# Layer 2 of a two-layer graph network: G as the stationary side, 8-bit adjacency as the moving side, four row blocks at once

**Profiler page.** The page is one execution under the profiler, slowest core; times in us unless marked ns, Lnnn a source line. Parts: engine busy times, 40 slices in busy tenths (PEclk is TensorE's granted clock), DMA queues, the critical chain, the costliest instruction groups (busy, mean ns, idle before and its releaser), DMA issues.

```text
span 1025.9 us, 17499 instructions
## 1 busy us (share of the span) xinstructions
PE 982.4 (96%) x5192; PEld 521.2 (51%) x5192; DVE 768.9 (75%) x1994; ACT 616.2 (60%) x792; POOL 160.6 (16%) x495
## 2 busy tenths in 40 slices
PE   5996999999999999999999999999799999999994
PEld 3752555555555555555555555555455555555552
DVE  1767798988988889889897898888875555555554
ACT  3566788888787878887888888788551101001010
POOL 1001121222213212232123121321220000000000
PEclk9998999999999999999999999999999999999997
DMA  5258999988999899889998899989864342433200
GB/s 194 83 171 199 246 226 206 238 226 222 242 205 257 226 203 242 215 236 234 206 253 218 214 241 212 260 218 205 189 127 67 88 98 61 98 74 80 56 20 18
DMA packets 357873, 181.52 MB, mean 177 GB/s; under 512 B 334546, under 2 KB 347604, under 8 KB 347604
## 3 DMA queue, kind: packets, MB, share of 16 engines
q1 hardware_dynamic: 357844, 181.17, 72.4%
HBM read 76.29 MB, written 20.97 MB: 95 GB/s over the span
## 4 chain that ended last, share of the span: by engine, by line
PE 91%; DVE 2%; issue 2%; ACT 2%; SPq 1%; DMA 1%; POOL 0%; ACTq 0%; DVEq 0%; POOLq 0%
PE s_E L418 31%; PE s_O L478 22%; PE s_O L431 20%; PE s_O L433 10%; PE s_E L472 3%; PE s_E L360 2%; SPq L307 1%; PE s_O L368 1%; PE s_E L368 1%; PE s_E L348 1%; DVE s_junk L779 1%; PE s_E L464 1%; ACT s_negs L627 1%; ACT s_U L635 1%; DMA s_PT<-s_X 0%
## 5 line engine op out<-in xcount | busy, mean ns | idle before, releaser
L418 PE MATMUL s_E<-s_hT,s_hI 128*128 128x512 f16 x1536 | 338.5, 381 | 9.3 <-DVE s_piecemax L837 9.3
L431 PE MATMUL s_O<-s_sup,s_PT 128*128 128x512 f16 x1024 | 336.2, 381 | 2.3 <-DMA s_PT<-s_X 2.3
L433 PE MATMUL s_O<-s_sup,s_PT 128*128 128x256 f16 x1024 | 280.1, 274 | 0.0
L418 PEld LDWEIGHTS s_E<-s_hT,s_hI 128*128 128x128 f16 x1536 | 150.4, 98 | 189.0 <-DVE s_piecemax L837 8.3
L478 PE MATMUL s_O<-s_hT,s_M 128*128 128x512 f16 x1024 | 231.3, 380 | 0.0
L651 ACT ACTIVATE s_M<-s_M,s_negmax 128x1024 f32<-128x1024 f32 x128 | 145.5, 1137 | 58.4 <-DVE s_negmax L844 58.4
L779 DVE SCALAR_TENSOR_TENSOR s_junk<-s_A 128x1024 f16<-128x1024 f32 x128 | 163.8, 1280 | 0.0
L431 PEld LDWEIGHTS s_O<-s_sup,s_PT 128*128 128x128 f16 x1024 | 100.2, 98 | 124.2 <-issue 4.0
L478 PEld LDWEIGHTS s_O<-s_hT,s_M 128*128 128x128 fp8e4 x1024 | 100.0, 98 | 111.0
L837 DVE CUSTOM_DVE_ANT_0 s_M<-s_E,s_negs 128x1024 f32<-128x1024 f32 x128 | 156.3, 1222 | 0.0
L661 ACT ACTIVATE s_M<-s_M 128x1024 f16<-128x1024 f32 x96 | 101.5, 1057 | 65.2 <-DVE s_M L849 57.2
(11 more groups left out here) (118 smaller groups left out, 737.1 us busy)
## 6 DMA issues: line engine op xcount, KB each, us to landing
s_A<-in_adj_dram SPq DMA_DIRECT2D x64, 1024.0 KB, 5.2
adj<-s_U SPq DMA_DIRECT2D x16, 1024.0 KB, 8.2
s_PT<-in_x_dram SPq DMA_DIRECT2D x8, 512.0 KB, 3.5
s_x<-in_x_dram SPq DMA_DIRECT2D x1, 4096.0 KB, 16.7
out_dram<-s_A SPq DMA_DIRECT2D x32, 128.0 KB, 1.7
s_PT<-s_M SPq DMA_TRANSPOSE x96, 4.6
s_PT<-s_X SPq DMA_TRANSPOSE x32, 4.4
s_PT<-in_L_gnn_edge_w_dram SPq DMA_DIRECT2D x1, 256.0 KB
```

Source lines behind the costliest of these rows:

```text
L418: last = nc.tensor.matmul(E[w % NE][:, half * CH:(half + 1) * CH], hI[:, b, s, k, :], hT[:, m, k, col:col + CH], start=(n == 0), stop=(n = ...
L431: nc.tensor.matmul(O[b][:, :], PT[:, w, t * P:(t + 1) * P], sup[:, j, :], start=(j == 0), stop=False)
L433: last = nc.tensor.matmul(O[b][:, 0:D], PT[:, w, PC + t * P:PC + (t + 1) * P], sup[:, j, 0:D], start=False, stop=(j == NB - 1))
```

**Old kernel.**

| what | value |
|---|---|
| median of 3 runs | 1026.51 us (1026.32 to 1028.6) |
| profiled execution: own time, span | 1027.71 us, 1025.9 us |
| busy share PE / DVE / ACT / POOL | 96% / 75% / 60% / 16% |
| layer 2 on TensorE | from about 760 us to the end of the span |
| last aggregation matmul of layer 2 | at about 1009.5 us, 16 us before the end |
| idle of TensorE from 730 us on, all waits | 8.3 us (4.0 + 2.3 + 1.5 + 0.5) |
| store of one row block, issue to landing | 1.7 us (median of 32) |
| store of a byte pair, issue to landing | 8.2 us (median of 16) |
| VectorE scalar_tensor_tensor with 128x1024 to f16 (L849) | 1229 ns |

**Computes.**

```python
def layer2(H, adj, W, b):
    A = adj + eye(4096)
    deg = sum(A, axis=0)
    d = deg ** (-0.5)
    A = d[:, None] * A * d[None, :]
    Hm = A @ H
    return tanh(Hm @ W.T + b)

x = layernorm(x + gat(x, adj, ...))
x = layernorm(x + layer2(x, adj, L1_W, L1_b))
```

**Modification.** The two sides of the layer-2 aggregation are swapped: 128x128 of G (high or low half, one of two column halves) is stationary, and 512 columns of adjacency bytes (two pairs of blocks) move. One group of four blocks is 32 x 4 matmuls of 512 columns and its result is already transposed; high and low half add up in PSUM. ScalarE and VectorE split the result into two f16 parts, and the linear is six f16 matmuls of 256 columns (three terms) for each block, put at steps 6, 12, 18 and 24 of the next group's 32; step 6 first waits until VectorE has split the group before. The self loop is added to the byte adjacency in layer 1 (`add_diagonal`), and the byte store waits for that. The reloads are now two at once, at the end of a group, and the order of reloads and row stores on SyncE is new. The last group is taken as two pairs with 256 moving columns, and its last two blocks are normalised together.

```diff
-        hm = A[:, 0, 0:D]
-        hmT = A[:, 0, D:2 * D].rearrange("p (k n) -> p k n", k=KD)
-        th = A[:, 0, 2 * D:3 * D]
+        AT8 = M.rearrange("p b n -> p (b n)").bitcast(F8).rearrange("p (a n) -> p a n", a=AB)
+        hm16 = A[:, 0, :].bitcast(F16).rearrange("p (b s k n) -> p b s k n", b=2, s=2, k=KD)
+        hm16_rows = hm16.rearrange("p b s k (c r l) -> p b s k c l r", c=2, l=2)
+        th = A[:, 1, 2 * D:4 * D].rearrange("p (b d) -> p b d", b=2)
...
-        HT_BANK, LIN_BANK = E[0][:, 0:CH], E[0][:, CH:PC]
+        DEG_BANK = E[0][:, 0:CH]
+        HB = [[E6[:, (2 * b + k) * CH:(2 * b + k + 1) * CH] for k in range(KD)] for b in range(2)]
+        LIN = [E[2][:, b * CH:b * CH + D] for b in range(2)]
...
-                sp.wait_ge(u_ready, 2 * (i + 1))
+                sp.wait_ge(diag_added, i + 1)
...
-            with sp.Fori(0, NB - 4 * AB + 1, 2 * AB) as j0:
-                for k in range(2 * AB):
-                    j = j0 + k
-                    if k % 2:
-                        sp.wait_ge(ag_done, j + 1)
-                        sp.sem_inc(sp_passed, 1)
-                        load_transposed(k // 2, adj8[bass.ds(j0 * (P // 2) + (AB + k // 2) * P, P), :])
-                    store_row(j, k % 2, out_rows[bass.ds(j, 1)].rearrange("a p d -> (a p) d"))
-            for j in range(NB - 2 * AB, NB):
+            def reload(g, c, source):
+                sp.wait_ge(ag_done, g + 1)
+                sp.sem_inc(sp_passed, 1)
+                load_transposed(c, source)
+
+            for g in range(2):
+                for c in range(2):
+                    reload(g, 2 * g + c, pair_rows(AB + 2 * g + c))
+            for j in range(4):
+                store_row(j, j % 2, out_rows[j])
+            with sp.Fori(1, NQ - 4, 2) as g0:
+                for q in range(2):
+                    for c in range(2):
+                        reload(g0 + q + 1, 2 * q + c, adj8[bass.ds((g0 + q + 1) * 2 * P + (AB + c) * P, P), :])
+                    for j in range(4):
+                        store_row(4 * (g0 + q) + j, j % 2,
+                                  out_rows[bass.ds(4 * (g0 + q) + j, 1)].rearrange("a p d -> (a p) d"))
+            for j in range(NB - 4 * 3, NB):
                 store_row(j, j % 2, out_rows[j])
...
-            def hm_transpose(j):
-                pe.wait_ge(hm_ready, j + 1)
+            def linear(j, c):
+
+                if not (isinstance(j, int) and j < 2):
+                    pe.wait_ge(lin_biased, j - 1)
+                for n, (k, s, m) in enumerate((k, s, m) for k in range(KD) for s, m in ((0, 0), (0, 1), (1, 2))):
+                    last = nc.tensor.matmul(LIN[c % 2], hm16_rows[:, c // 4, s, k, c % 4 // 2, c % 2, :],
+                                            w16[:, m, k, :], start=(n == 0), stop=(n == 3 * KD - 1))
+                last.then_inc(lin_ready, 1)
+
+            def aggregate_tile(b, jj):
+
                 for k in range(KD):
-                    last = nc.tensor.transpose(HT_BANK[:, k * P:(k + 1) * P], hm[:, k * P:(k + 1) * P], ident[:, :])
-                last.then_inc(hmt_ready, 1)
-
-            def hm_linear(j, first=False):
-                pe.wait_ge(hmt_copied, j + 1)
-                if not first:
-                    pe.wait_ge(lin_biased, j)
-                for k in range(KD):
-                    last = nc.tensor.matmul(LIN_BANK[:, 0:D], hmT[:, k, :], w1T[:, k, :],
-                                            start=(k == 0), stop=(k == KD - 1))
-                last.then_inc(lin_ready, 1)
-
-            def aggregate_tile(c, jj):
-
-                return nc.tensor.matmul(O[c % 2][:, :], AT8[:, c // 2, jj * P:(jj + 1) * P, c % 2], G[:, jj, :],
-                                        start=(jj == 0), stop=(jj == NB - 1))
-
-            def aggregate(j, c, between):
-
-                if c % 2 == 0:
-                    pe.wait_ge(at_loaded[c // 2], 2 * (j - c) + 16)
-                pe.wait_ge(o2_read, j - 1)
-                pe.sem_inc(ag_passed, 1)
+                    for s in range(2):
+                        last = nc.tensor.matmul(
+                            HB[b][k], G[:, jj, s * D + k * P:s * D + (k + 1) * P],
+                            AT8[:, 2 * b:2 * b + 2, jj * 2 * P:(jj + 1) * 2 * P],
+                            start=(jj == 0 and s == 0), stop=(jj == NB - 1 and s == 1))
+                return last
+
+            def aggregate(g, b, early=False):
+
+                for c in range(2):
+                    pe.wait_ge(at_loaded[2 * b + c], 8 * (g - b) + 16)
+                if not early:
+                    pe.wait_ge(hb_split, 2 * (g - 1))
+                    pe.sem_inc(ag_passed, 1)
                 for jj in range(NB):
-                    last = aggregate_tile(c, jj)
-                    for at, i, first in between:
-                        if jj == at:
-                            hm_transpose(i)
-                        if jj == at + 4:
-                            hm_linear(i, first)
+                    last = aggregate_tile(b, jj)
+                    if jj == 6:
+                        pe.wait_ge(hb_split, 2 * g)
+                    if jj in (6, 12, 18, 24):
+                        linear(4 * (g - 1) + jj // 6 - 1, 4 * (1 - b) + jj // 6 - 1)
                 last.then_inc(ag_done, 1)
 
 
-            pe.wait_ge(o_read, NB - 1)
+            pe.wait_ge(w1_split, 1)
             pe.wait_ge(at_loaded[0], 16)
-            for jj in range(NB + LEAD):
-                if jj < NB:
-                    pe.wait_ge(g_split, jj + 1)
-                    last = aggregate_tile(0, jj)
-                if jj == NB - 1:
-                    last.then_inc(ag_done, 1)
-                if jj == LEAD:
-                    pe.wait_ge(o_read, NB)
-                if jj >= LEAD:
-                    last = aggregate_tile(1, jj - LEAD)
+            pe.wait_ge(at_loaded[1], 16)
+            for jj in range(NB):
+                pe.wait_ge(g_split, jj + 1)
+                last = aggregate_tile(0, jj)
             last.then_inc(ag_done, 1)
-            aggregate(2, 2, [(8, 0, True), (NB - 8, 1, False)])
-            for j in range(3, 2 * AB):
-                aggregate(j, j, [(8, j - 1, False)])
-            with pe.Fori(2 * AB, NB - 2 * AB + 1, 2 * AB) as j0:
-                for c in range(2 * AB):
-                    aggregate(j0 + c, c, [(8, j0 + c - 1, False)])
-            hm_transpose(NB - 1)
-            hm_linear(NB - 1)
+            aggregate(1, 1, early=True)
+            with pe.Fori(2, NQ - 3, 2) as g0:
+                for b in range(2):
+                    aggregate(g0 + b, b)
+            aggregate(NQ - 2, 0)
+
+            def aggregate_pair(c, linears):
+
+                pe.wait_ge(at_loaded[2 + c], 8 * (NQ - 2) + 16)
+                for jj in range(NB):
+                    for k in range(KD):
+                        for s in range(2):
+                            last = nc.tensor.matmul(
+                                HB[1 - c][k][:, 0:2 * P], G[:, jj, s * D + k * P:s * D + (k + 1) * P],
+                                AT8[:, 2 + c, jj * 2 * P:(jj + 1) * 2 * P],
+                                start=(jj == 0 and s == 0), stop=(jj == NB - 1 and s == 1))
+                    if jj == 7:
+                        pe.wait_ge(hb_split, 2 * (NQ - 1) + 2 * c)
+                    if jj >= 7 and (jj - 7) % 6 == 0 and linears:
+                        linear(*linears.pop(0))
+                last.then_inc(ag_done, 1)
+
+            pe.wait_ge(hb_split, 2 * (NQ - 2))
+            aggregate_pair(0, [(NB - 8 + c, c) for c in range(4)])
+            aggregate_pair(1, [(NB - 4 + c, 4 + c) for c in range(2)])
+            pe.wait_ge(hb_split, 2 * (NQ + 1))
+            for c in range(2, 4):
+                linear(NB - 4 + c, 4 + c)
...
-            def copy_hmT(j):
-                act.wait_ge(hmt_ready, j + 1)
-                nc.scalar.copy(hmT[:, :, :], HT_BANK[:, 0:D].rearrange("p (k n) -> p k n", k=KD)
-                               ).then_inc(hmt_copied, 1)
-
-            def tanh(j):
+            def high_hm(g, b):
+                act.wait_ge(ag_done, g + 1)
+                if not (isinstance(g, int) and g < 2):
+                    act.wait_ge(lin_ready, 4 * (g - 1))
+                for k in range(KD):
+                    nc.scalar.activation(hm16[:, b, 0, k, :], HB[b][k], ACT.Copy, scale=1.0 / HM_SCALE
+                                         ).then_inc(hb_high, 1)
+
+            def tanh(j, b):
                 act.wait_ge(lin_biased, j + 1)
-                nc.scalar.activation(th[:, :], th[:, :], ACT.Tanh).then_inc(tanh_done, 1)
-
-            with act.Fori(0, NB, 1) as j:
-                copy_hmT(j)
-                tanh(j)
+                nc.scalar.activation(th[:, b, :], th[:, b, :], ACT.Tanh).then_inc(tanh_done, 1)
+
+            for g in range(2):
+                high_hm(g, g)
+                for j in range(4):
+                    tanh(4 * g + j, j % 2)
```

(180 more changed lines are left out.)

**Predicted.** The prediction took TensorE to bound layer 2. From 1026.5 us it took off 25 for the linear and added 52 for stalls, 10 for the slow clock and 6 for smaller terms: 1069.5, rounded to 1070 us, range 1040 to 1084.

**Outcome.** Change in run time: +6.5%.

The changed kernel takes 1094.12 us (median of 4 runs, 1092.88 to 1095.79) against 1027.32 us before (4 runs, 1026.32 to 1028.6): ratio 1.0646, 95% interval 1.0628 to 1.0664. It is slower by 67 us. The forecast was 1070 us in a range of 1040 to 1084.

The account below looks back on a forecast made before the run.

Parts of the forecast that it names:

- The gain from the linear: Layer 2 on TensorE: f32 transposition and linear, 46.3 us, go; 192 f16 matmuls, 21.7 us, come; 25 us gained.
- The wait of TensorE at a group boundary: Layer 2, groups 2 to 6: TensorE stalls 10.5 us for the split, five times, 52 us.
- The half clock behind each wait: TensorE after each layer-2 stall: clock at half for about 4 us, 2 us lost each time, 10 us.
- Layer 1: Smaller term: the diagonal and later byte store in layer 1 cost +2 us.
- The end: Tail of the last block: one more row tail between its two bias additions, +2 us.
- the 256-column matmuls of the last group: Smaller term in layer 2: the last group's 256-column matmuls cost +2 us.
- The aggregation itself: Layer 2 on TensorE: does not shrink, same number of columns before and after, about 226 ns per 512-column matmul.
- the prediction's other way out: First row's store leaves before the two reloads, no group waits for its split: 1007 us; chance of faster 0.14.

**Why the prediction was wrong in size and right in cause.**

The kernel became slower because, at five of the group boundaries of layer 2, SyncE issues two transpositions, the reloads of the adjacency, ahead of the row store that frees an output buffer. VectorE waits for that buffer, and TensorE then waits 10.7 to 11.7 us for VectorE's split. With nothing changed but two row stores put ahead of the reloads the kernel took 1024.25 us instead of 1094.12: that order costs 70 us, more than the whole loss of 67 us. With the order kept and four output buffers instead of two it took 1023.73 us. The prediction named this chain and gave 1070 us in a range of 1040 to 1084; the time was 1094. It fell outside because the gain was put too high and nearly every loss too low:

- **The gain from the linear was put at 25 us and was 14 us.** This is the step that failed most. The prediction added busy times, 12.6 us of f32 transpositions and 33.7 us of f32 linears. A busy time holds the pipeline's length of the last matmul in each batch, which overlaps the next batch (four f32 matmuls show 1.03 us, and the next instruction starts after 0.86 us). From start to start the two cost 0.22 + 0.86 = 1.08 us a block, 35 us in all, not 46; the new f16 linear costs 0.65 us a block, 21 us, as predicted (21.7). With the row stores put ahead of the reloads, and so without the waits, layer 2 from its first to its last aggregation matmul took 1004.5 - 763.3 = 241.1 us against 254.8 us before, 13.7 us less. The Trainium skill, in Perfetto Trace Analysis, section Tensor Engine Instruction (MATMUL, LD_WEIGHTS), says that the end of a TensorE instruction is estimated by the profiler and not measured. By that rule a cost is better taken from starts. No run here shows how the ends come about; the trace does show that the lengths can't be added up, as a 512-column matmul has a mean length of 380 ns and the next starts 216 ns later.
- **The wait of TensorE at a group boundary was put at 10.5 us and was 11.3 us, five times.** The prediction had the first row's store wait behind two reloads, VectorE's tail of the third row wait for that store, and the next split stand behind that tail. The count of five, the groups and the order of the chain came out as said: 10.4 us of queue for the two reloads, 2.1 us to the landing of the store, 3.3 us of tail, 1.3 us of split. With one transposition ahead of the store instead of two the wait was 6.0 us (one run).
- **The half clock behind each wait was put at 2 us and was 2.7 us.** The prediction carried over about 4 us at half that it had read behind an idle of 4.0 us in the kernel before. That stretch also held a second idle of 2.3 us, so it was not the same case. After the idles of 10.7 to 11.7 us the granted clock stood at 0.50 for 5.1 to 6.0 us, and from start to start the 6 + 24 matmuls behind such a wait took 8.35 to 8.79 us instead of 5.83, 13.5 us over the five.
- **Layer 1 was put at +2 us and was +8.8 us.** Two operations of the change sit in the set-up, where TensorE has nothing else to do: ScalarE makes the diagonals ahead of its first copy of x, and VectorE splits W1, which frees a PSUM bank for the first projection, behind its copy of the second x group. That was 5.3 us to the first score matmul; with both placed elsewhere the kernel took 1088.7 us instead of 1094.12. The prediction had read the diff's work and not where in its queue it stood. The other 3.5 us lie mostly at the last byte store, which waits for the diagonal and left at 732.25 instead of 724.00 us (5.3 us of that is the later set-up, 3.0 us its own), with the transpositions of the last block's weights queued behind it: TensorE waited 4.9 us for them instead of 2.3. With these transpositions issued first the kernel took 1089.5 us, 4.6 us less by the medians; its trace accounts for 3.3 us of that. About 0.9 us of layer 1 was not traced further.
- **The end was put at +2 us and was +2.3 us**; the 256-column matmuls of the last group were put at +2 us and cost nothing: 24 of them between two linears take 3.27 - 0.65 = 2.62 us, 109 ns each, half of 216.
- **The aggregation itself did not get faster or slower with 8-bit data moving**, as predicted: 215.8 ns for 512 columns after, 215.7 ns before, from start to start. The Trainium skill, in TensorE: Matmul & The Clock Gate, section Weight-path perf modes — Fast Weight Load (FWL) and DoubleRow, says that without DoubleRow fp8 runs at the speed of bf16. These matmuls have one side in 8 bits and the other in f16, so the rule bears on them only by likeness; by it swapping the sides moves nothing on TensorE, and the trace agrees.

The sum of what was measured from start to start: -13.7 (linear) + 57.3 (waits; 56.5 as idle time) + 13.5 (clock) + 8.8 (layer 1) + 2.3 (end) = 68 us, the difference of the two spans. Without the waits and their clock it is -3, and the two kernels without them came out 3.6 and 4.1 us below the kernel before. So the prediction's other way out, 1007 us if the first store gets out ahead of the reloads, was too low as well: with the stores ahead the kernel took 1024.25 us, mostly by the same two steps, the gain of the linear and layer 1.

**What to carry to other kernels.**

Read the order of each DMA-issuing queue as you read an engine's: a transposition held it for about 5 us, and every store behind it is late by that. A late store costs only if a later instruction of a busy engine needs its buffer, so count buffers against the longest stretch in which stores can't leave, and put the small store whose data are ready ahead of the large reload that only waits for the group's end. Size a gain on TensorE by the distance of starts, not by busy times, and look at where new set-up work stands in its queue when the first matmul hangs on that queue.

**What the runs showed of the hardware.**

- Issuing a transposition of 1 MB of adjacency bytes took SyncE's queue 4.6 to 6.4 us (median 4.8 of 16) in the changed kernel, against 0.33 us for a row store of 128 KB, and its data landed 7.1 us (median) after the start of the issue. The Trainium skill, in DMA: Bandwidth & Descriptors, section Issuing engines are not separate DMA queues, calls the sequencer's time to initiate a DMA usually small relative to the DMA itself; here it was two thirds of it, and the measurement decides for this form.
- Behind five waits of 10.7 to 11.7 us the granted clock stayed at 0.50 for 5.1 to 6.0 us of matmuls, so a wait in the middle of dense matmuls cost about a quarter more than its own length (13.5 us on 57.3). Behind five waits of 5.8 to 6.2 us, in the one run with one transposition ahead of the store, it stayed there for 2.7 to 5.8 us (9.3 us lost on 31). The loss differed between waits of the same length.
